# Three moves in a two-layer transformer kernel: who stacks the first maxima, the order inside the expert loop, and where the causal mask is applied

### What does this kernel compute?

```python
# third block, causal attention
scores = jnp.einsum('bhqd,bhkd->bhqk', q, k) * (1.0 / np.sqrt(d))
causal = jnp.triu(jnp.ones((s, s), dtype=bool), k=1)
scores = jnp.where(causal[None, None, :, :], -jnp.inf, scores)
attn = jax.nn.softmax(scores, axis=-1)
out = jnp.einsum('bhqk,bhkd->bhqd', attn, v)
...
# fourth block, one expert on its tokens
g = jnp.clip(x @ wg.T, -ALPHA, ALPHA)
u = jnp.clip(x @ wu.T, -ALPHA, ALPHA)
return jax.nn.silu(g) * u @ wd.T
```

### What does the change do?

The first four maxima stackings of the second attention go to GpSimd's DMA queue, and SyncE waits for the first of them before it issues `stack_middle(2)` and `stack_middle(3)`. In the expert loop TensorE does the down product of block s-3 before it turns the hidden rows of block s-2; the copy of the turned hidden rows goes from VectorE to ScalarE; VectorE's tag steps are put between steps that wait for each other. In sequences 0 to 3 of the second attention the mask product on the scores by key is left out, and GpSimd sets the masked entries to zero after the exponential; TensorE's value products wait for that.

```diff
@@ SyncE
             save_middle(3)
+            wait_maxima(sp, 1, 0)
             stack_middle(2)
             stack_middle(3)
...
             for b in range(SEQS):
-                stack_maxima(b)
+                if b >= POOL_NEGS:
+                    stack_maxima(b)
@@ GpSimd
+            stack_maxima(1, 0)
             pool.iota(iota_p[:, :], [[0, 1]], base=0, channel_multiplier=1,
...
+            for b in range(POOL_MASKS):
+                for h in range(HEADS):
+                    i = b * HEADS + h
+                    diagonal = p_ring[1][:, i % P_RING, :].rearrange("p (a q) -> p a q", a=3)[:, 0:3:2, :]
+                    pool.wait_ge(exp_ready[1], i + 1)
+                    pool.affine_select(out=diagonal, in_=diagonal, compare_op=ALU.is_ge, fill=0.0, base=0,
+                                       pattern=[[0, 2], [1, P]], channel_multiplier=-1).then_inc(exp_masked, 1)
+                    if b and h == NORMS[0] - 1:
+                        scale_rows(b - 1)
+                    if h == COPY_MAX and b + 1 < POOL_NEGS:
+                        stack_maxima(1, b + 1)
             pool.wait_ge(xs_cleared, 16)
-            scale_rows(0)
-            scale_rows(1)
-            scale_rows(2)
             scatter(0, 0, 5)
@@ ScalarE
+            def copy_hidT(b, p, again):
+                act.wait_ge(hid_turned, b + 1)
+                if again:
+                    act.wait_ge(y_ready, b - 1)
+                act.activation(hidT[:, p, :], bank[4 + p][:, 0:P], ACT.Copy).then_inc(hidT_copied, 1)
+
             def act_step(s, p, q, first=8, stored=None):
+                if first >= 3:
+                    copy_hidT(s - 3, 1 - p, first >= 5)
                 copy_xbT(s, p)
+                if first >= 4:
+                    store_y(s - 4, p, q, stored)
                 if first >= 1:
                     gate_tanh(s - 1, 1 - p)
-                if first >= 4:
-                    store_y(s - 4, p, q, stored)
@@ TensorE
-                                    start=True, stop=(n == 0))
-                    if n == 1:
+                                    start=True, stop=(n == 0 or b < POOL_MASKS))
+                    if n == 1 and b >= POOL_MASKS:
                         ins = pe.matmul(dst[:, at:at + P], identb[:, :], mask_t[:, :], start=False, stop=True)
...
-                pe.wait_ge(exp_ready[n], (i + 1) * ROUND)
+                pe.wait_ge(exp_masked if n == 1 and b < POOL_MASKS else exp_ready[n], (i + 1) * ROUND)
...
             def finish_step(s, e, n, p, first=8):
+                if first >= 3:
+                    down(s - 3, e[n - 3], 1 - p, first >= 5)
                 if first >= 2:
                     turn_hidden(s - 2, p, first >= 4)
-                if first >= 3:
-                    down(s - 3, e[n - 3], 1 - p, first >= 5)
@@ VectorE
             def dve_step_moe(s, p, q, first=8, stored=None):
+                clip(s - 1, 1 - p)
+                product(s - 1, 1 - p)
                 read_tags(s - 1, (q - 1) % 4)
-                clip(s - 1, 1 - p)
-                if first >= 2:
-                    copy_hidT(s - 2, p, first >= 4)
+                if first >= 4:
+                    find_nearest(s - 4, q)
                 hidden(s - 1, 1 - p, first >= 3)
                 if first >= 4:
                     find_rows(s - 4, q, stored)
```

More of the change, by code:

```diff
@@ L116, in first_pairs @@
     return [divmod(k, count) for k in range(count + LEAD[layer])]
+POOL_NEGS, POOL_MASKS = 4, 4
 UP_AT, CLIP_AT, HIDDEN_AT, DOWN_AT, ADD_AT = 1, 2, 6, 8, 12
@@ L387, in two_block_kernel @@
         negT_copied = [sem(f"negT_copied{n}") for n in range(2)]
-        neg_stacked = [sem(f"neg_stacked{n}") for n in range(2)]
+        neg_by_pool = sem("neg_by_pool")
+        neg_by_sp = sem("neg_by_sp")
         st_ready = [sem(f"st_ready{n}") for n in range(2)]
         exp_ready = [sem(f"exp_ready{n}") for n in range(2)]
+        exp_masked = sem("exp_masked")
         pv_ready = [sem(f"pv_ready{n}") for n in range(2)]
@@ L505, in wait_saved, with wait_maxima @@
                 eng.wait_ge(saved[n][j % SLOTS], (j // SLOTS + 1) * 16)
+        def wait_maxima(eng, n, b):
+            if n == 0:
+                eng.wait_ge(neg_by_pool, (b + 1) * 32)
+            elif b < POOL_NEGS:
+                eng.wait_ge(neg_by_pool, (SEQS + b + 1) * 32)
+            else:
+                eng.wait_ge(neg_by_sp, (b + 1 - POOL_NEGS) * 32)
         def mid_bank(job):
@@ L607, in stack_maxima @@
                     dst = qs[1][b // CS][rows, :, b % CS * SEQ:(b % CS + 1) * SEQ]
-                    sp.dma_start(dst, negT[half * HEADS:(half + 1) * HEADS, :]).then_inc(neg_stacked[1], 16)
+                    sp.dma_start(dst, negT[half * HEADS:(half + 1) * HEADS, :]).then_inc(neg_by_sp, 16)
             def load_experts(first, last):
@@ L615, in _ @@
             for b in range(SEQS):
-                stack_maxima(b)
+                if b >= POOL_NEGS:
+                    stack_maxima(b)
                 if b in (2, 4, 6):
                     sp.wait_ge(st_ready[1], b * HEADS)
-                    sp.wait_ge(neg_stacked[1], (b + 1) * 32)
+                    wait_maxima(sp, 1, b)
                 if b == 2:
@@ L703, in stack_maxima @@
                     dst = qs[n][b // CS][rows, :, b % CS * SEQ:(b % CS + 1) * SEQ]
-                    pool.dma_start(dst, negT[part * HEADS:(part + 1) * HEADS, :]).then_inc(neg_stacked[n], 16)
+                    pool.dma_start(dst, negT[part * HEADS:(part + 1) * HEADS, :]).then_inc(neg_by_pool, 16)
             for b in range(SEQS):
@@ L889, in copy_maxima @@
                 if b:
-                    act.wait_ge(neg_stacked[n], b * 32)
+                    wait_maxima(act, n, b - 1)
                 act.activation(negT[:, :], st_bank[RING_AT[n]["m", b, 0] % 3][0:2 * HEADS, 0:SEQ // 2].bitcast(BF16),
@@ L1016, in _ @@
             end = trips * 4
+            copy_hidT(end - 3, 1, True)
+            store_y(end - 4, 0, 0, (trips - 1) * 16)
             gate_tanh(end - 1, 1)
-            for j in range(4):
-                store_y(end - 4 + j, j % 2, j, (trips - 1) * 16)
+            copy_hidT(end - 2, 0, True)
+            store_y(end - 3, 1, 1, (trips - 1) * 16)
+            copy_hidT(end - 1, 1, True)
+            store_y(end - 2, 0, 2, (trips - 1) * 16)
+            store_y(end - 1, 1, 3, (trips - 1) * 16)
             for q in range(4):
@@ L1346, in attention @@
                 for b in range(SEQS):
-                    pe.wait_ge(neg_stacked[n], (b + 1) * 32)
+                    wait_maxima(pe, n, b)
                     if n == 0:
@@ L1923, in clip, with product @@
                                   CLAMP, -CLAMP, ALU.min, ALU.max).then_inc(gu_clipped, 1)
-            def hidden(b, p, again):
+            def product(b, p):
                 dve.wait_ge(gu_clipped, b + 1)
@@ L1929, in hidden @@
                                          op0=ALU.mult, op1=ALU.mult).then_inc(hid_step, 1)
+            def hidden(b, p, again):
                 dve.wait_ge(hid_step, b + 1)
@@ L1935, in hidden @@
                                          op0=ALU.add, op1=ALU.mult).then_inc(hid_ready, 1)
[L1937 to L1941, removed]
             def read_tags(b, q):
@@ L1947, in read_tags, with find_nearest @@
                                   ALU.subtract).then_inc(dest_read, 1)
-            def find_rows(b, q, stored):
+            def find_nearest(b, q):
                 dve.wait_ge(dest_read, b + 1)
@@ L1953, in find_rows @@
                                   ).then_inc(dest_near, 1)
+            def find_rows(b, q, stored):
                 dve.wait_ge(dest_near, b + 1)
@@ L1977, in _ @@
             dve_step_moe(end, 0, 0, stored=(trips - 1) * 16)
-            copy_hidT(end - 1, 1, True)
             for j in range(1, 4):
+                find_nearest(end - 4 + j, j)
                 find_rows(end - 4 + j, j, (trips - 1) * 16)
```

### What did one profiled run look like?

The page is one execution under the profiler, slowest core; times in us unless marked ns, Lnnn a source line. Parts: engine busy times, 40 slices in busy tenths (PEclk is TensorE's granted clock), DMA queues, the critical chain, the costliest instruction groups (busy, mean ns, idle before and its releaser), DMA issues.

```text
span 755.8 us, 14789 instructions
## 1 busy us (share of the span) xinstructions
PE 577.3 (76%) x4226; PEld 393.3 (52%) x4227; DVE 483.6 (64%) x1431; ACT 322.4 (43%) x790; POOL 229.7 (30%) x326
## 2 busy tenths in 40 slices
PE   4996677998896897179879787656899999999200
PEld 2663444654585555157667565434666666666100
DVE  4558546784269865236686856658566666666578
ACT  2550545668474473045645565430344333444100
POOL 2441000003111043000015253475255555555500
PEclk9996789999999799579989899966799999999755
DMA  7789949200000049921106151353344444443392
GB/s 216 203 251 240 211 102 269 72 3 3 1 1 2 0 119 269 243 81 44 66 3 225 37 205 44 144 186 131 89 116 124 125 126 119 125 122 116 105 408 92
DMA packets 50398, 95.20 MB, mean 126 GB/s; under 512 B 8676, under 2 KB 40620, under 8 KB 48556
## 3 DMA queue, kind: packets, MB, share of 16 engines
q1 hardware_dynamic: 41772, 71.21, 33.5%
q0 software_dynamic: 7424, 19.15, 7.0%
q10 hardware_dynamic: 1152, 4.19, 1.4%
HBM read 58.54 MB, written 35.59 MB: 125 GB/s over the span
## 4 chain that ended last, share of the span: by engine, by line
PE 54%; DVE 22%; DMA 7%; issue 6%; ACT 5%; SPq 3%; POOL 2%; DVEq 0%; ACTq 0%; POOLq 0%
PE banks L1427 9%; PE banks L1442 7%; PE banks L1217 6%; DMA arena<-negT 5%; PE banks L1173 4%; DVE arena L1997 4%; PE banks L1050 4%; PE banks L1238 3%; DVE mx L1722 3%; PE banks L1436 3%; PE banks L1118 2%; PE banks L1414 2%; PE banks L1056 2%; DVE mx L1725 2%; PE banks L1332 1%
## 5 line engine op out<-in xcount | busy, mean ns | idle before, releaser
L936 ACT ACTIVATE arena<-banks 128x512 f32<-128x512 f32 (+1 forms) x256 | 130.7, 547 | 124.8 <-PE banks L1220 75.3
L1217 PE MATMUL banks<-arena 98*128 98x256 bf16 (+1 forms) x512 | 97.0, 275 | 55.5 <-DMA arena<-negT 35.6
L1722 DVE TENSOR_REDUCE mx<-banks 128x4 f32<-128x1024 f32 x64 | 76.0, 1220 | 34.2 <-PE banks L1173 34.2
L1217 PEld LDWEIGHTS banks<-arena 98*128 98x128 bf16 x512 | 48.2, 103 | 90.4 <-DMA arena<-negT 36.9
L1173 PE MATMUL banks<-arena 96*128 96x256 bf16 (+1 forms) x512 | 89.1, 281 | 5.1 <-DVE mx L1722 3.6
L792 POOL DMA_INDIRECT results_by_token<-attn_w,goes x80 | 78.9, 986 | 36.9 <-issue 34.8
L1725 DVE TENSOR_REDUCE mx<-banks 128x4 f32<-128x1024 f32 (+1 forms) x48 | 58.2, 1222 | 49.3 <-PE banks L1177 49.0
L1427 PE MATMUL banks<-arena,attn_w 128*128 x320 | 84.4, 387 | 0.7 <-issue 0.6
L762 POOL DMA_INDIRECT rows_by_expert<-arena,bpb x64 | 62.8, 981 | 30.9 <-issue 17.6
L995 ACT ACTIVATE attn_w<-attn_w 128x128 f32<-128x128 f32 x80 | 24.8, 310 | 102.0 <-DVE attn_w L1922 102.0
L1173 PEld LDWEIGHTS banks<-arena 96*128 96x128 bf16 x512 | 52.8, 105 | 22.7 <-DVE mx L1722 7.3
(11 more groups left out here) (230 smaller groups left out, 1116.4 us busy)
## 6 DMA issues: line engine op xcount, KB each, us to landing
arena<-parts_dram SPq DMA_DIRECT2D x72, 256.0 KB, 7.1
pvs<-rows_by_expert SPq DMA_DIRECT2D x80, 130.0 KB, 2.1
parts_dram<-arena SPq DMA_DIRECT2D x24, 384.0 KB, 4.7
arena<-in SPq DMA_DIRECT2D x2, 2304.0 KB, 8.7
rows_by_expert<-zero SPq DMA_DIRECT2D x1, 4160.0 KB, 23.8
arena<-results_by_token SPq DMA_DIRECT2D x8, 512.0 KB, 12.2
arena<-results_by_token ACTq DMA_DIRECT2D x8, 512.0 KB, 12.6
arena<-in SPq DMA_DIRECT2D x2, 1920.0 KB, 8.4
```

The costliest lines, as they stand in the source:

```text
L936: act.activation(p_ring[n][:, i % P_RING, :], st_bank[RING_AT[n]["s", b, s] % 3][:, 0:P_WIDTH[n]], ACT.Exp, scale=HD ** -0.5).then_inc(exp ...
L1217: ins = pe.matmul(dst[:, at:at + SEQ - q0], keys, q_rows(n, slice(0, ROWS), s, b, q0, SEQ - q0), start=True, stop=(n == 0))
L1722: ins = dve.tensor_reduce(out, src.rearrange("p (q h k) -> p q h k", q=QT, k=nk), AX.X, ALU.max)
```

### How fast was the old version?

| what | number |
|---|---|
| time, median of 3 runs | 753.37 us (753.37 to 756.66) |
| the profiled execution, its time and its span | 757.77 us, 755.8 us |
| PE busy | 577.3 us (76%) |
| DVE busy | 483.6 us (64%) |
| ACT busy | 322.4 us (43%) |
| POOL busy | 229.7 us (30%) |
| scores by key (L1217), PE idle before them | 55.5 us, 35.6 of it until the DMA of `negT` |
| causal mask products on the scores by key (L1220) | 256, mean 231 ns |
| hidden, turned, copied by VectorE (L1941), one | 0.28 us |
| GpSimd's affine select on 128x128 f32, one | 298 ns |
| DMA of the maxima, issue to landing, min/median/max | 1.7/2.0/9.6 us |

### Faster or slower?

The edit saved 5.5% of the run time.

The changed kernel took 715.6 us (median of 10 runs, 713.12 to 718.3) beside 758.75 us (median of 10, 753.37 to 761.95) for the kernel before on the same chips: a ratio of 0.9447, with a 95% interval of 0.9418 to 0.9476. The prediction was 714 us, in a range of 703 to 730. The profiled execution spans 713.7 us beside 755.8.

A forecast was written before the change was run, and what follows sets the result against it. The prediction took the kernel to lose time to TensorE's idle wait for the first maxima, VectorE and TensorE holding each other in the expert loop, and mask products: 753.4 - 16 - 20 - 3, about 714 us, between 703 and 730.

The forecast's parts named there:

- place in SyncE's queue: Start of second attention: maxima's DMA issued late behind SyncE's stacking loads, 20.29 us idle; own queue gives 18 us less.
- the 16 counted: Start of second attention: 18 us less from an earlier first score, with 2 us given back.
- the wait feared for the second maxima: Second attention: loads held back run under sequence 0 and may delay the second maxima; 2 us given back.
- VectorE and TensorE hold each other: Expert loop: hidden rows turned 0.14 us after VectorE finished them; four blocks to fall from 8.62 to 7.4 us.
- 22 us over 18 trips: Expert loop: 22 us less, counted as 20 because ScalarE, GpSimd's scatter and block loads come close to the same pace.
- the pace that the prediction had read from the loop's start: Expert loop's start: TensorE alone kept 1.63 us a block.
- 3 us for 128 short products: Second attention: mask products worth perhaps 5 us, against a GpSimd select of some 0.5 us per head; 3 us less counted.
- The sum: Whole kernel: 753.4 - 16 - 20 - 3, about 714 us.

### Why was the prediction right?

The time fell by 43 us, from 758.75 to 715.6 in the medians, for two causes of about the same size. First, the second attention's first scores no longer wait 21.1 us for one small DMA: with that part alone the kernel took 736.58 us beside 757.51, a ratio of 0.974. Second, the expert loop's pace went from some 8.55 to some 7.4 us for four blocks, mainly because VectorE, which set it, was relieved: with the loop's edits alone the kernel took 733.83 us beside 757.51, a ratio of 0.969. The two ratios multiply to 0.944, and the whole change measured 0.9447. The third part, the mask, brought nothing that could be measured.

**The first maxima.** The prediction said that the wait was one of place in SyncE's queue, that the landing itself would take 2 us, and that 18 us would be saved, less 2 for later maxima delayed by the loads held back. From ScalarE's copy of the maxima to the first score the time went from 21.12 to 3.21 us, 17.9 us less; in the profiled executions the score came 19.9 us earlier, of which 2.0 are an earlier copy that has nothing to do with the change, since the copy lay between 303.28 and 305.29 us in all eight traces. By itself this part gave 19.7 us (15.8 to 23.6), so the 16 counted were a little low: the wait feared for the second maxima came, 2.0 us long, but with the mask products in place it was 0.8 us in one trace and none in another. The split was shown by moving the DMA to GpSimd's queue without holding the stacking loads back: from copy to score it then took 7.55 us. So 13.6 us were the queue's order and 4.3 us the traffic beside it. In that run the scores that wait for the small DMA started while the stacking loads were still being issued, but 5.6 us after its last issue, in place of 1.2 with the loads held back. The Trainium skill ("DMA: Bandwidth & Descriptors", Queues, rings and completion order) says that each DMA engine takes turns between the queues that have work, packet by packet. The trace agrees: the small DMA on its own queue neither waited for the end of the loads nor went ahead undisturbed. Whether SyncE's own queue would do as well, with the maxima put ahead of the later loads, was not run.

**The expert loop.** The prediction said that VectorE and TensorE hold each other, and estimated 7.4 us for four blocks and 22 us over 18 trips, of which it counted 20. Measured were 7.30 to 7.57 us, 7.38 in the mean, and 21.6 us for the stage (22.0 with the loop's edits alone). The pace and the gain were right; that the two hold each other was only half so, since VectorE held TensorE and not the other way. The trace of before shows it in what VectorE waited for between 560 and 640 us (line waited for, its releaser, us in total, times, longest; `tag`, `near` and `goes` are the tag steps, `attn_w` L1934 the hidden rows):

```profile
DVE goes L1957 <- DVE near L1952: 9.7, 38, 0.3
DVE tag L1946 <- issue: 6.1, 19, 0.5
DVE attn_w L1934 <- DVE attn_w L1928: 4.7, 21, 0.2
DVE attn_w L1934 <- issue: 3.8, 17, 0.2
```

Every one of them is a wait for its own last result or a gap for which the profile names no releaser (`issue`), none for another engine. In after the same stretch reads (L1957 is the clip now, L1970 the hidden rows):

```profile
DVE attn_w L1957 <- PE banks L1462: 9.3, 21, 0.8
DVE attn_w L1970 <- issue: 2.6, 17, 0.2
```

VectorE now waits for TensorE's products, and TensorE sets a pace of 1.63 us a block inside a trip, the pace that the prediction had read from the loop's start. The runs confirm it: giving the hidden rows more time on TensorE, as a single edit, changed nothing (758.44 us beside 757.36), taking work and self-waits from VectorE alone took 15.3 us off the loop, and the TensorE edit on top of it 6.8 more. Why TensorE's old order costs these 6.8 us, some 0.4 a trip, once VectorE is free was not traced further.

**The mask.** The prediction counted 3 us for 128 short products off TensorE. This is the term that was not seen: with the products put back and all else as changed the kernel took 715.23 us, against 715.6. The runs' noise, some 4.5 us to either side, would hide 3 us, but the traces show none up to sequence 3 either: from the first score to the copy of the fifth maxima the changed kernel took 61.94 us, and two kernels with the products in place took 62.63 and 61.64. The mechanism was there and was lost again. Sequence 0, from its first score to the copy of the second maxima, took 5.93 us without the products and 6.95 with them. Then TensorE stood idle for 2.0 us, where it was 0.8 with the products put back, until the second maxima's DMA had come, and in the four microseconds behind that wait its granted clock was 0.50 and then 0.66, where it stayed at 1.00 with the products put back. The 2 us that the prediction gave back for this wait thus belong to the mask's move as much as to the loads held back. This is one trace of the changed kernel; that the wait and the lower clock come in every execution was not shown.

**The base, and luck.** The sum started from 753.4 us, the median of the three runs then known, while ten runs gave 758.75. The forecast was thus a gain of 5.2%, and 5.5% were measured. That 714 and 715.6 us lie so close is in part luck: the base was 5.4 us too low and the gain of 39 us some 4 too small.

### What carries over to other kernels?

A small DMA on which TensorE waits belongs in a queue with nothing ahead of it, and bulk loads that are not yet needed can wait until it has landed: here the first took 13.6 us off and the second 4.3. Where two engines look equally bound in a loop, ask the profile what each waits for: here the one that waited only for itself set the pace, and an edit for the other one brought nothing until the first was relieved. Work taken off a busy engine is worth only the stretches in which that engine ends the wait: one microsecond gained by TensorE in sequence 0 went into a longer wait for the next DMA, and 128 products gone were not seen in the time.

### What did the runs show of the hardware?

The granted clock at the expert loop's start differed between executions with the same instructions there. From after, and from the kernel with the mask products put back, each with the ten microseconds from the loop's first turn (window; length; busy times of PE, PEld, DVE, ACT, POOL; granted clock; DMA share; GB/s):

```profile
511.30:521.30 10.00, 9.85 (x39) 7.88 (x40) 4.43 (x18) 4.11 (x15) 0.00 (x0) 0.70 0.15 41
```

```profile
513.40:523.40 10.00, 9.39 (x49) 7.57 (x50) 5.53 (x24) 5.17 (x19) 1.23 (x2) 1.00 0.20 54
```

In both, TensorE came from the shared expert's last products, done at the lower level of 1.2 GHz, and 1.7 us of idle time. In the one it stayed at 1.2 GHz for some six microseconds more, in the other it ran at 2.4 GHz from the first turn. The loop stage took 168.41 and 166.33 us. Of the eight traces the second of these was the only one that began the loop at the full clock; the others had 0.68 to 0.71 in these ten microseconds. Some two microseconds can thus come and go between two executions of the same loop.

The second attention differs in the same way. The kernel with the maxima's move alone and the one with the mask products put back run the same instructions from the first score by key to the loop's first turn. That stage took 200.83 us at a mean granted clock of 0.91 in the one, and 204.93 at 0.88 in the other: more than the 3 us that the mask was forecast to bring.
